# Reordering the first cross attention: the first element's output and the next norm move ahead, and the four-bit weights are transposed inside the second element's norm

## The edit

In the loop over the tiles, the first element's inverse goes from the sixth round to the end of the fifth, its division on VectorE from behind the sixth search to behind the seventh, and its addition to x from behind the seventh to behind the eighth. On TensorE its output product goes to the eighth round. The mean of the next norm goes behind the seventh tile's value products and ahead of the last tile's transpose, and the variance and square go ahead of the last tile's value products and copy. The transposes of the feed-forward weights leave the loop: they are split into three calls, use banks 4, 5 and 6 instead of 0, 1 and 5, and stand around the mean and the variance of the second element's norm.

```diff
@@ -951,22 +951,19 @@
             b_qkv_pe(pe, 0)
             b_score_pe(pe, 0)
             norm_pe(pe, "B1", 1, 7, x[:, cols(1)], (x_new.at(("A", 1)),))
-            for n in range(TILES + 1):
-                if n == TILES - 2:
+            for n in range(TILES):
+                if n == TILES - 1:
                     b_out_pe(pe, 0)
-                if n == TILES - 1:
+                    b_values_pe(pe, n - 1)
                     norm_mean_pe(pe, "C1", 0, 4, x[:, cols(0)], (x_new.at(("B", 0)),))
-                if n < TILES:
-                    b_turn_pe(pe, n)
+                b_turn_pe(pe, n)
                 if n == 0:
                     b_qkv_pe(pe, 1)
                     b_score_pe(pe, 1)
-                if n == TILES:
-                    norm_var_pe(pe, "C1", 0, 4)
-                if n > 0:
+                if 0 < n < TILES - 1:
                     b_values_pe(pe, n - 1)
-                if n == NT:
-                    c_w_pe(pe)
+            norm_var_pe(pe, "C1", 0, 4)
+            b_values_pe(pe, TILES - 1)
             c_xn_pe(pe, 0)
             b_out_pe(pe, 1)
 
@@ -1016,22 +1013,20 @@
             b_qkv_act(act, 0)
             b_score_act(act, 0)
             norm_act(act, "B1", 1, 7, 0)
-            for n in range(TILES + 1):
-                if n == NT + 1:
-                    b_inv_act(act, 0)
-                if n == TILES - 2:
+            for n in range(TILES):
+                if n == TILES - 1:
                     b_bias_act(act, 0)
-                if n < TILES:
-                    b_exp_act(act, n)
-                else:
-                    norm_sq_act(act, "C1", 0, 4)
+                    b_turn_act(act, n - 1)
+                b_exp_act(act, n)
                 if n == 0:
                     b_qkv_act(act, 1)
                     b_score_act(act, 1)
-                if n > 0:
+                if 0 < n < TILES - 1:
                     b_turn_act(act, n - 1)
                 if n == NT:
-                    c_w_act(act)
+                    b_inv_act(act, 0)
+            norm_sq_act(act, "C1", 0, 4)
+            b_turn_act(act, TILES - 1)
             norm_root_act(act, "C1", 0, 4, 0)
             b_inv_act(act, 1)
             b_bias_act(act, 1)
@@ -1062,10 +1057,9 @@
                 b_top_dve(dve, n)
                 if n == 0:
                     norm_mul_dve(dve, "B1", 1)
-                if n == TILES - 3:
+                if n == TILES - 2:
                     b_norm_dve(dve, 0)
-                if n == TILES - 2:
-                    out_dve(dve, "B", 0, Bb[:, 3:4], B_Y[0])
+            out_dve(dve, "B", 0, Bb[:, 3:4], B_Y[0])
             norm_sub_dve(dve, "C1", 0, 4, x[:, cols(0)])
             norm_mul_dve(dve, "C1", 0)
             b_norm_dve(dve, 1)
@@ -1124,32 +1118,32 @@
         def w_back_dve(dve):
             dve.tensor_tensor(Cw, Wv(), wide(wb[:, 0, :], 70), ALU.mult).then_inc(*q4_w.mark("w"))
 
-        C_W = (0, 1, 5)
-
-        def c_w_pe(pe):
-            pe.wait_ge(*q4_w.at("w"))
-            for j, off in enumerate((0, 24, 48)):
-                k = C_W[j]
-                take(pe, k)
-                for ch in range(3):
-                    m = min(128, I0 - 128 * ch)
-                    if j < 2:
-                        last = pe.transpose(ps[:, k, 128 * ch:128 * ch + m],
-                                            Cw[0:m, off + 8 * ch:off + 8 * ch + 8, :].rearrange("p a b -> p (a b)"), ident[0:m, 0:m])
-                    else:
-                        last = pe.transpose(ps[0:m, k, 128 * ch:128 * ch + 128],
-                                            Cw[:, off + 8 * ch:off + 8 * ch + m // FB, :].rearrange("p a b -> p (a b)"), ident[:, :])
-                last.then_inc(*full[k].mark(("C", "w", j)))
-
-        def c_w_act(act):
-            for j, dst in enumerate((gT, uT)):
-                act.wait_ge(*full[j].at(("C", "w", j)))
-                act.activation(dst, ps[:, j, 0:I0], ACT.Copy).then_inc(*turned4.mark(("w", j)))
-                read(act, j, turned4, ("w", j))
-            act.wait_ge(*full[C_W[2]].at(("C", "w", 2)))
-            step(act, act_step, act.activation(dT[:, 0:2, :], ps[:, C_W[2], 0:256].rearrange("p (a b) -> p a b", a=2), ACT.Copy))
-            act.activation(dT[0:96, 2, :], ps[0:96, C_W[2], 256:384], ACT.Copy).then_inc(*turned4.mark(("w", 2)))
-            read(act, C_W[2], turned4, ("w", 2))
+        C_W = (4, 5, 6)
+
+        def c_w_pe(pe, j):
+            off, k = 24 * j, C_W[j]
+            if j == 0:
+                pe.wait_ge(*q4_w.at("w"))
+            take(pe, k)
+            for ch in range(3):
+                m = min(128, I0 - 128 * ch)
+                if j < 2:
+                    last = pe.transpose(ps[:, k, 128 * ch:128 * ch + m],
+                                        Cw[0:m, off + 8 * ch:off + 8 * ch + 8, :].rearrange("p a b -> p (a b)"), ident[0:m, 0:m])
+                else:
+                    last = pe.transpose(ps[0:m, k, 128 * ch:128 * ch + 128],
+                                        Cw[:, off + 8 * ch:off + 8 * ch + m // FB, :].rearrange("p a b -> p (a b)"), ident[:, :])
+            last.then_inc(*full[k].mark(("C", "w", j)))
+
+        def c_w_act(act, j):
+            k = C_W[j]
+            act.wait_ge(*full[k].at(("C", "w", j)))
+            if j < 2:
+                act.activation((gT, uT)[j], ps[:, k, 0:I0], ACT.Copy).then_inc(*turned4.mark(("w", j)))
+            else:
+                step(act, act_step, act.activation(dT[:, 0:2, :], ps[:, k, 0:256].rearrange("p (a b) -> p a b", a=2), ACT.Copy))
+                act.activation(dT[0:96, 2, :], ps[0:96, k, 256:384], ACT.Copy).then_inc(*turned4.mark(("w", 2)))
+            read(act, k, turned4, ("w", j))
 
         def c_xn_pe(pe, b):
             pe.wait_ge(*normed.at(("C1", b)))
@@ -1159,7 +1153,11 @@
             last.then_inc(*full[b].mark(("C", b, "x")))
 
         def c_pe(pe):
-            norm_pe(pe, "C1", 1, 7, x[:, cols(1)], (x_new.at(("B", 1)),))
+            c_w_pe(pe, 0)
+            norm_mean_pe(pe, "C1", 1, 7, x[:, cols(1)], (x_new.at(("B", 1)),))
+            c_w_pe(pe, 1)
+            norm_var_pe(pe, "C1", 1, 7)
+            c_w_pe(pe, 2)
             c_xn_pe(pe, 1)
             for b in range(B):
                 pe.wait_ge(*q4.at(("x", b)))
@@ -1209,7 +1207,11 @@
             act.activation(e_, e_, ACT.Exp, scale=-1.0).then_inc(*expg.mark((b, half)))
 
         def c_act(act):
-            norm_act(act, "C1", 1, 7, 0)
+            c_w_act(act, 0)
+            norm_sq_act(act, "C1", 1, 7)
+            c_w_act(act, 1)
+            norm_root_act(act, "C1", 1, 7, 0)
+            c_w_act(act, 2)
             for b in range(B):
                 act.wait_ge(*full[2].at(("C", b, "xt")))
                 act.activation(xqT[:, b, :], ps[:, 2, :], ACT.Copy).then_inc(*turned4.mark(("x", b)))
```

## The computation

```python
# cross attention, B = 2 elements, 512 query rows, 154 context rows, d = 128
q = query @ Wq.T + bq
k = mem_state @ Wk.T + bk
v = mem_state @ Wv.T + bv
scores = jnp.einsum('btd,bsd->bts', q, k) / np.sqrt(d)
# only the 32 largest scores of each row stay, the others become -inf
attn = jax.nn.softmax(masked_scores, axis=-1)
x = x + (jnp.einsum('bts,bsd->btd', attn, v) @ Wo.T + bo)

# feed-forward part, H = 128, I = 352
xn = layernorm(x)                       # mean and variance over the last dim
xq = fp4_quant_dequant(xn)              # blocks of 16: scale = max|x| / 6
gate = xq @ fp4_quant_dequant(w_gate).T
up = xq @ fp4_quant_dequant(w_up).T
h = fp4_quant_dequant(silu(gate) * up)
x = x + h @ fp4_quant_dequant(w_down).T
```

## Where the time went without the edit

| what | value |
|---|---|
| median of 3 executions | 1667.17 us |
| lowest, highest | 1661.9, 1668.22 us |
| the profiled execution's own time | 1669.83 us |
| span of the profile | 1667.9 us |
| mean granted TensorE clock | 0.959 |
| PE busy (share of the span) | 1531.1 us (92%) |
| DVE busy | 1170.8 us (70%) |
| ACT busy | 922.0 us (55%) |
| POOL busy | 623.8 us (37%) |

### Profiler output for the unedited kernel

One profiled execution on the slowest core, in us unless ns is written; L12 is line 12 of the kernel. 1 busy time (PEld: TensorE's weight loads), 2 busy tenths in 40 slices (PEclk: granted clock), 3 DMA queues, 4 the chain that ended last, 5 costly groups with the idle time before them and its releaser, 6 DMA issues.

```text
span 1667.9 us, 37573 instructions
## 1 busy us (share of the span) xinstructions
PE 1531.1 (92%) x15357; PEld 788.0 (47%) x15357; DVE 1170.8 (70%) x2014; ACT 922.0 (55%) x1626; POOL 623.8 (37%) x578
## 2 busy tenths in 40 slices
PE   7787668999999999889999999999999999999996
PEld 2545434545555554333535455453545545363543
DVE  5786575657666665346777878687787877778783
ACT  2435432453445344345667767666776767676673
POOL 5462000010001000104565656555564655556461
PEclk9899677999999999889999999999999999999998
DMA  7143210000000000203142423313242331324120
GB/s 244 41 129 137 95 27 1 8 22 1 22 6 17 22 1 1 97 1 117 22 133 68 138 86 90 129 36 132 69 137 73 103 125 40 125 77 137 57 82 14
DMA packets 52393, 119.38 MB, mean 72 GB/s; under 512 B 15488, under 2 KB 20352, under 8 KB 50816
## 3 DMA queue, kind: packets, MB, share of 16 engines
q1 hardware_dynamic: 52224, 116.99, 21.5%
HBM read 37.52 MB, written 0.52 MB: 23 GB/s over the span
## 4 chain that ended last, share of the span: by engine, by line
PE 65%; DVE 16%; ACT 11%; issue 4%; DMA 2%; POOL 2%; SPq 0%; DVEq 0%; ACTq 0%; POOLq 0%
PE ps L436 5%; PE ps L426 5%; PE ps L292 4%; PE ps L274 4%; PE ps L390 3%; PE ps L284 3%; PE ps L1699 3%; PE ps L407 3%; PE ps L1645 3%; PE ps L1703 2%; ACT big L558 2%; PE ps L1665 2%; DVE nm L676 2%; DVE big L628 2%; ACT big L570 2%
## 5 line engine op out<-in xcount | busy, mean ns | idle before, releaser
L727 POOL TENSOR_TENSOR big<-big 128x512 f32<-128x512 f32 x112 | 144.2, 1288 | 282.3 <-DMA big<-big 281.8
L736 POOL TENSOR_TENSOR big<-big,nm 128x384 f32<-128x384 f32 x224 | 185.1, 847 | 157.0 <-DVE nm L669 157.0
L627 DVE TENSOR_TENSOR big<-ps,big 128x512 f32<-128x512 f32 x224 | 153.8, 686 | 65.9 <-ACT sq L504 40.6
L2059 POOL TENSOR_TENSOR big<-big 128x512 f32<-128x512 f32 x24 | 31.2, 1324 | 415.7 <-ACT big L1834 415.7
L1973 DVE TENSOR_TENSOR big<-ps,fix 128x512 f32<-128x512 f32 x192 | 119.2, 683 | 55.3 <-PE ps L1645 54.9
L558 ACT ACTIVATE big<-big 128x384 f32<-128x384 f32 x224 | 109.3, 523 | 86.3 <-DVE big L679 84.1
L628 DVE TENSOR_TENSOR big<-ps,big 128x512 f32<-128x512 f32 x224 | 152.5, 681 | 0.0
L728 POOL TENSOR_TENSOR big<-big 128x512 f32<-128x512 f32 x112 | 146.2, 1305 | 0.0
L426 PE MATMUL ps<-big 128*64 128x64 f32 x3584 | 131.2, 227 | 12.8 <-ACT big L570 12.8
L426 PEld LDWEIGHTS ps<-big 128*64 128x64 f32 x3584 | 116.6, 140 | 52.7 <-ACT big L570 34.5
L676 DVE TENSOR_REDUCE nm<-ps 128x4 f32<-128x384 f32 x224 | 112.5, 544 | 30.4 <-PE ps L390 27.8
(11 more groups left out here) (307 smaller groups left out, 2833.1 us busy)
## 6 DMA issues: line engine op xcount, KB each, us to landing
big<-big SPq DMA_DIRECT2D x224, 256.0 KB, 2.4
big<-big SPq DMA_DIRECT2D x112, 128.0 KB, 2.4
big<-in_F_w SPq DMA_DIRECT2D x18, 512.0 KB, 4.0
big<-in_zero SPq DMA_DIRECT2D x8, 1088.0 KB, 12.6
big<-big SPq DMA_DIRECT2D x84, 64.0 KB, 2.0
big<-in_D_w SPq DMA_DIRECT2D x12, 256.0 KB, 3.1
big<-in_F_wo SPq DMA_DIRECT2D x6, 512.0 KB, 3.7
big<-in_F_w SPq DMA_DIRECT2D x6, 341.0 KB, 3.3
```

The source lines that it names most:

```text
L627: dve.tensor_tensor(tmp[:, i, w, :], ps[:, k, :], tb[:, 2 * w, :], ALU.mult).then_inc(*part.mark((key, b, p, 0)))
L736: pool.tensor_tensor(v, v, nm[:, p % 3, 16 + 4 * h:20 + 4 * h].unsqueeze(2).to_broadcast([128, 4, KW]), ALU.mult)\
```

## On the chip

The edit hardly moved the run time (-0.37%).

| what | before | after |
|---|---|---|
| median of 10 executions each, side by side | 1665.49 us (1661.36 to 1669.16) | 1659.12 us (1656.83 to 1661.36) |
| ratio, 95% interval | | 0.9963 [0.9950, 0.9976], 6.2 us less (4.0 to 8.3) |
| the profiled execution's own time | 1669.83 us | 1660.09 us |
| span of the profile | 1667.9 us | 1658.1 us |
| mean granted TensorE clock | 0.959 | 0.962 |

What follows compares the result with a forecast made beforehand. No engine was taken as full; a chain of waits across TensorE, ScalarE, VectorE and GpSimd bound the place. Root 2.1 to 2.9 us earlier, less 0.1 to 0.5, left 2.4: 1667.2 - 2.4 = 1664.8 us, range 1660.0 to 1669.0.

Steps and rivals of the forecast that it cites:

- the inverse and the division: First element, cross attention: inverse starts near 176.9 us when the fourth tile's value products end, division near 178.3 instead of 180.86.
- the output product: First element's output product on TensorE, behind two more tiles: near 184.2 us against 184.54, only 0.3 us won.
- the seventh tile's products and the variance: Before the next norm's root: products 1.8 to 2 us, mean ready near 189, root 2.1 to 2.9 us earlier.
- What the order itself does: First element's norm: subtraction follows the mean at 189.0 to 189.7 us; before, it waited for the last search until 190.36.
- the second inverse: Behind the variance: last value products now lie ahead of this inverse and cost back 0.1 to 0.5 us.
- the moved transposes: Second element's norm: three weight transposes and copies, about 0.85 and 0.6 us each, fit in TensorE's waits at near no cost.
- The rival: Second norm: transposes and copies do not fit, pushing it 4.4 us in all, giving 1669.2 us; no separate chance given.

## Afterwards

### Why the prediction was wrong

**What the gain consists of.** The change makes the kernel 6.2 us faster (4.0 to 8.3, 1665.49 to 1659.12 us). In the two profiles 4.84 us of it lie between GpSimd's first subtraction in the cross attention and the copy of the first element's rounded input (53.30 against 48.46 us). That subtraction is the mark from which all times "behind the mark" below are counted. The cause is the shorter chain from the first element's division to the root of the next norm, and it takes both halves of the change: with the weight work moved alone the stretch got 1.16 us shorter, with the new order alone 1.92. The weights alone leave the search between addition and subtraction (3.86 us from one to the other), and the order alone brings the output product 2.35 us later than before. These are single profiles with different granted clocks, so the 1.8 us by which the two fall short of 4.84 are not shown to come from the order alone. With transposes that nothing reads added in TensorE's wait in both kernels, the granted clock was 0.50 from 9 to 18.5 us and 1.00 from 19 to 32 us behind that first subtraction in both, and the whole change brought the root 3.88 us and the copy 4.19 us forward. Roughly half of that is VectorE's last top-32 search: with it alone put back behind the addition the subtraction came 1.79 us and the root 2.05 us later, the last 0.26 of that with a slower variance (1.40 us against 1.12). Before, this search stood in the way twice: VectorE did it between the addition and the subtraction, and TensorE waited 1.94 us for the last tile's transpose, which follows from it through ScalarE and GpSimd, ahead of the variance.

**Right: the inverse and the division are set free.** I had the inverse begin when the fourth tile's value products end, and the division 2.6 us earlier. It came 2.49 us earlier (17.90 against 20.39 us), and 2.34 us earlier with the weights moved alone.

**Right: little of it reaches the output product.** TensorE has two more tiles of transposes and value products ahead of it. I had 0.3 us earlier, and it was 0.35 (23.72 against 24.07 us).

**Wrong: the output product, the seventh tile's products and the variance, priced at the half clock.** I gave those value products 1.8 to 2 us, let the mean be ready near 189 us on the scale of before, and put the root 2.1 to 2.9 us earlier. From the start of the output product near 184.2 us to a mean ready near 189 that leaves about 1.9 us for the output product too, and from the subtraction to the root about 1.9 for the variance; the mean itself was in the sum with about 1 us. Measured, the output product took 1.54 us (1.92 before), the products 1.06 (two groups of 0.61 us that overlap; 1.92 for those of the sixth tile before), the mean 1.10 and the variance 1.13 (1.91 before). The subtraction came at 187.9 on that scale (27.39 us behind the mark), against my 189.0 to 189.7, and the root 4.63 us earlier (30.04 against 34.67). I had carried the half clock of before (0.50 from 182.5 to 188.5 us) over to an order in which the waits lie elsewhere. Granted was 1.00 from 183.7 to 190.7 us of the trace after, through the products, the mean and the variance. With the half-clock lengths in place of the three measured ones the root would come 2.0 us later (an estimate from these rows), so 2.6 us earlier than before, inside my 2.1 to 2.9. No run had the half clock throughout, so that figure stays an estimate. What the order itself does was in the sum: the subtraction follows the mean at once, where before it stood behind a search that lasts the same at either clock (3.87 us from addition to subtraction before, 3.86 with transposes added in TensorE's wait and the full clock).

**Wrong in a small thing: the second inverse.** I took 0.1 to 0.5 us off because the last value products go behind the variance. They stood behind it before as well; what the change moves ahead of the mean and away from the variance are the seventh tile's products. From root to second inverse it is 1.34 us before and after (34.67 to 36.01 and 30.04 to 31.38): ScalarE is busy that long with the root, and the products fit beside it. Where the clock was at its half behind the root, as in the second profile of the kernel before, the inverse waited for them and came 1.71 us behind it, so the term depends on the clock and not on the change.

**Right: the moved transposes cost nothing.** From the second element's addition to x to the copy it takes 11.43 us before, after and with either half alone, and from that addition to the root of the second element's norm 7.13 to 7.14 us in all four. The rival, that the weight work would push the second norm by 4.4 us, is out.

**The clock is a cause of its own, and partly luck.** The kernel before with 14 unread transposes in TensorE's wait was 5.0 us faster (3.2 to 6.8), 2.72 of it in this stretch, with no work moved. In the trace before, TensorE sat idle for 3.7 us; the granted clock was 1.00 there until it fell at 182.0 us, 0.3 us before the work began again (0.93 over 178.97 to 182.47 us), and 0.50 for the next 6 us. With the added transposes, which left 2.1 us of that wait, it was 0.99 and then 1.00. The Trainium skill, "TensorE: Matmul & The Clock Gate", section "HAM oscillation — how this bites in real kernels", says that a wait for data between bursts of matmuls can be long enough for the array to be throttled again, so that the next burst starts at the lower clock. The pair of profiles agrees: 0.50 behind the 3.7 us wait, 1.00 behind the 2.1 us one. The same kernel profiled twice had its low stretches in different places (in the second the clock was at 0.50 already ahead of the wait), so a single pair of profiles can't tell how much of the 4.84 us is clock; by the pair with the added transposes, where the change brought 4.19 us, 0.65 us of it is not order. Over the whole kernel the added transposes alone (5.0 us) bring about as much as the whole change (6.2 us), and the two kernels that have them measured 1659.47 and 1658.31 us, too close to show the 4.19.

**What the range missed.** The time is 5.7 us below the 1664.8 predicted: 1.7 us because the kernel before measured 1665.49 and not 1667.17 over ten executions, 2.4 us in the stretch above (4.84 against 2.4), and 1.6 us that lie elsewhere. The last part is inside the measurement's interval. From the copy to the end the profiled executions took 1454.1 and 1454.7 us for the kernel before, 1451.0 for the changed one and 1447.8 to 1453.7 for the others, in no order that follows the change; so no run here says whether that part belongs to it.

### What to carry to other kernels

Where a chain passes through TensorE, price its steps at either clock and take both ends into the range: the clock of the old order does not carry over once the waits move. Look for work of another engine that stands between two links of the chain, here a 3 us search between an addition and a subtraction. Two reorderings may need each other: in one profile each they gave 1.16 and 1.92 us alone and 4.84 together, part of which may be the clock. Before a forecast, profile the kernel before more than once, or set two kernels against each other at the same granted clock.

### What the runs showed of the hardware

Work that nobody reads made two kernels quicker in the stretch of some 50 us around the change: 14 transposes in the kernel before by 2.72 us, 12 in the changed kernel by 2.07 us. In both the granted clock was at 1.00 behind a wait of TensorE that they shortened (from 3.69 to 2.09 us and from 2.88 to 0.62 us), where it was at 0.50 without them. Over the whole kernel this is shown for the one before (0.9970, at most 0.9981), and not for the changed one (1658.31 against 1659.12 us in separate comparisons).

In all five profiles without the added transposes the clock was at 0.50 behind that wait, and in all three with them at 1.00. In two of the five it had been at 1.00 in the wait and fell before its end; in the other three it had been at 0.50 ahead of the wait already.

TensorE was busy without a pause for 8.5 us at the half clock in both kernels with the added work (10 to 18.5 us behind the mark), so a busy engine alone did not have the full one. The view by stretch of the changed kernel with the 12 transposes (stretch, length, busy us of PE, PEld, DVE, ACT and POOL, granted clock, DMA share, GB/s):

```profile
169.99:178.49 8.50, 8.50 (x42) 8.50 (x42) 7.18 (x32) 3.44 (x10) 1.02 (x2) 0.50 0.48 198
```

The added work was all transposes. The Trainium skill, "TensorE: Matmul & The Clock Gate", section "Part 4: PE-mode transpose", says that the full clock does not engage for the transpose mode. Here the clock rose from 0.50 to 1.00 while the added float32 transposes ran, in both kernels (18.6 us behind the mark): the 14 took 1.81 us, the 12, most of them at the half clock, 2.47 us. For these the measurement decides. Whether they brought the clock up and kept it there as work, or only by leaving a shorter wait, no run separates.
